# Row pieces of a streamed adjacency matrix loaded 4096 columns wide into paired places of one array

## The chip, the cores and the metric

One NeuronCore of a Trainium2 chip runs the whole kernel. The metric is the device time of one execution in microseconds; the median of three runs of the kernel before is 1019.53 us (1019.36 to 1020.8). The profile is of one execution of its own.

## The reference

One graph layer with a pre-norm and a residual, in float32, with N = 8192 nodes, 128 features and a dense 8192x8192 adjacency matrix (256 MiB):

```python
h = jnp.maximum(_layernorm(x, axis=-1), 0.0)
A_hat = adj + jnp.eye(N)
d_inv_sqrt = jnp.sum(A_hat, axis=1) ** (-0.5)
A_norm = d_inv_sqrt[:, None] * A_hat * d_inv_sqrt[None, :]
out = x + relu(A_norm @ (h @ W.T))
```

What matters for the order of the work: a row of A_hat can be used as a source of features only once the sum of that whole row is known, and that sum needs all 8192 columns. The matrix is far larger than the on-chip memory.

## The kernel before, in words

The 8192 nodes are cut into G = 16 strips of B = 512. adj is held in DRAM twice: as it is (adj), and block by block transposed (adj_t), where a 512x512 block is 1 MB that lies contiguous, 8 KB for each of 128 partitions. A block (strip i, column b) of adj_t serves the matmul of row strip i with the scaled features S of strip b, and, where it is a first load, also the row sums of strip i. Everything that is streamed goes into one of SLOTS = 19 places of 8 KB per partition (`slot0` to `slot18`).

There are three kinds of load. "first" is a block of adj_t that is both summed on VectorE (L679 to L691) and multiplied on TensorE (L833). "far" is a piece of whole rows of adj, 128 rows by up to 2048 columns (8 KB per partition), that is only summed, by one ScalarE activation with an accumulator (L627). "again" is a block of adj_t that lies in a region already summed as far, loaded later for its multiplication alone. For strip g the columns up to g+3 are taken as first loads, the G-1-(g+3) blocks of 512 columns beyond them as far pieces: L55 cuts that width into equal pieces of at most four blocks. Strips 0 to 11 have such a width, of 12 down to 1 blocks, each for four quarters of 128 rows: 96 far loads, of 4, 3, 2 and 1 blocks (40, 44, 8 and 4 of them).

Strips 0 to 7 get their scale factors quarter by quarter (PARTS): when the last far piece of a quarter is summed, VectorE folds the partial sums (L739, L743) and adds the near sum (L758), GpSimd raises it to the power -0.5 (L603), ScalarE scales the features of the quarter into S (L642), and only then may TensorE use them (the wait on s_ready ahead of L833). From strip 8 on the four quarters go in one. Until S of column b is there, a first block (i, b) loaded ahead of it stays in its place. The bands of three such columns past the diagonal hold about 1 + 2 + 3 + 4 = 10 places at a time.

The order is made on the host by `Plan`: it steps through time with set durations for every engine and for the DMA, picks the next load when its model of the DMA is free (L177), takes known blocks first while fewer than BACKLOG = 5 of them wait for TensorE (L193), and otherwise the near and far loads of the strip in turn. It picks the place that has been free longest (L210). The result is one timeline, of which each engine runs its own entries in order. SyncE issues every streamed load in the order of the plan (L533 to L545). Ahead of each it waits until the former user of the place has been summed and multiplied (`slot_free`, L501 to L508); a load behind a waiting one waits too.

Of the kernel before, what the change touches and what calls it, by code (L numbers as in the profile page):

```python
# [9 lines left out]
P = 128  # L10
SUB = 4
B = P * SUB
BANDS = (3,) * 16
SLOTS = 19
# [6 lines left out]
HELD = 1  # L21
POOL_S = 0
FOLD_FROM = 5
WARM_UNTIL = 0
OWN_FIRST = (1,) * 16
PARTS = (4,) * 8 + (1,) * 8
# [7 lines left out]
class Load:  # L34


    def __init__(self, kind, strip, column, part, columns):
        self.kind, self.strip, self.column, self.part, self.columns = kind, strip, column, part, columns
        self.block, self.summed = kind != "far", kind != "again"
        self.chunk = 0  # L40


class Plan:


    def __init__(self, G):
# [5 lines left out]
        far_left = []  # L52
        for g in range(G):
            wide = (G - 1 - last_kept[g])
            cuts = [c * wide // (-(-wide // SUB)) for c in range(-(-wide // SUB) + 1)] if wide else [0]  # L55
            self.far_chunks.append(len(cuts) - 1)
            row = []
            for a in range(SUB):
                for k in range(len(cuts) - 1):
                    r = Load("far", g, last_kept[g] + 1 + cuts[k], a, (cuts[k + 1] - cuts[k]) * B)  # L60
                    r.chunk = k
                    row.append(r)
            far_left.append(row)
# [8 lines left out]
        rows_total = len(in_order)  # L72
        unsummed = [0] * G
        rows_left = [rows_total] * G

        self.loads, self.blocks, self.sessions, self.slots, self.parked_rows = [], [], [], [], []
        events, later = [], []
# [2 lines left out]
        slot_busy = [None] * SLOTS  # L80
# [70 lines left out]
        while len(self.blocks) < G * rows_total or dve_jobs or act_jobs or pe_jobs or pool_jobs or holder:  # L151
            t += step
            assert t < 3000
            for x in [x for x in later if x[0] <= t]:
                later.remove(x)
                k = self.slots[x[1]]
                slot_busy[k].discard(x[2])
                if not slot_busy[k]:
                    slot_busy[k] = None
                    slot_free_at[k] = t  # L160
            for x in [x for x in flight if x[0] <= t]:
                flight.remove(x)
                n = x[1]
# [13 lines left out]
            if dma <= t and None in slot_busy:  # L177
                while g < G and not (near_left[g] or far_left[g]):
                    g += 1
                ahead = len({x[0] for x in units} | {x[0] for x in waiting if known(self.loads[x[0]].column)}) + sum(  # L180
                    self.loads[n].block and known(self.loads[n].column) for _, n in flight)
                r = None
                choice = [("first", h) for h in range(g, G if g >= G - 1 else G - 1)]
                choice += [("again", i) for i in range(min(g + 1, G))]
                if run in choice:
                    choice = [run] + choice
                for k, (kind, i) in enumerate(choice):
                    left = again_left[i] if kind == "again" else near_left[i]
                    usable = [b for b in left if known(b)]
                    if usable and ((kind, i) == run or len(usable) >= min(len(left), 1 if HELD and i in holder else LEAST[g])):  # L190
                        r = Load(kind, i, usable[0], 0, B)
                        break
                if not (r and (g == G or ahead < BACKLOG[g])):  # L193
                    fresh = [b for b in near_left[g] if not known(b)] if g < G else []
                    own = [b for b in near_left[g] if known(b)] if g < G else []
                    if g < G and far_left[g] and not (FAR_LAST[g] and (fresh or OWN_FIRST[g] and own)):
                        r = far_left[g][0]
                    elif g < G and far_left[g] and OWN_FIRST[g] and own and not fresh:
                        r = Load("first", g, own[0], 0, B)
                    elif fresh:  # L200
                        r = Load("first", g, fresh[0], 0, B)
                if r and r.block and not known(r.column) and slot_busy.count(None) < KEEP_FREE:
                    r = None
                if r:
                    left = {"far": far_left, "again": again_left, "first": near_left}[r.kind][r.strip]
                    left.remove(r if r.kind == "far" else r.column)
                    if r.block and known(r.column):
                        run = (r.kind, r.strip)
                    n = len(self.loads)
                    slot = min((k for k in range(SLOTS) if slot_busy[k] is None), key=lambda k: slot_free_at[k])  # L210
                    self.slots.append(slot)
                    put(t, "fetch", n)
                    dma = max(dma, t - step) + US_MB * r.columns / (4 * B if r.kind == "far" else B)
                    slot_busy[slot] = {k for k, on in (("multiply", r.block), ("sum", r.summed)) if on}
                    self.loads.append(r)
                    if r.block:
                        units_left[n] = len(self.parts[r.column])
                    if r.kind == "first":
                        unsummed[r.strip] += 1
                    flight.append((dma + US_LAND, n))  # L220
# [156 lines left out]
def gcn_kernel(nc, x, adj, adj_t, wT, out):  # L377
# [8 lines left out]
    with ctx:  # L386
# [12 lines left out]
        row_of = [s["row"] for s in plan.sessions]  # L399
        parked_rows = plan.parked_rows  # L400

        slot = [sb(f"slot{k}", [P, SUB, B]) for k in range(SLOTS)]
        S = sb("S", [P, G, SUB, D])
        parked = sb("parked", [P, len(parked_rows), B])
        halves = sb("halves", [P, 2, B])
# [66 lines left out]
        uses, former = [], []  # L472
        for n, k in enumerate(slots):
            uses.append(slots[:n].count(k))
            former.append(max((m for m in range(n) if slots[m] == k), default=None))
        far_no, half_no, block_no, eye_no = {}, {}, {}, {}
        total_no, degree_no, scale_no = {}, {}, {}
        row_adds = [0] * G
# [20 lines left out]
            eng.wait_ge(landed[slots[n]], 16 * (uses[n] + 1))  # L499

        def slot_free(eng, n):  # L501
            m = former[n]
            if m in far_no:
                eng.wait_ge(far_summed, far_no[m])
            if m in half_no:
                eng.wait_ge(halved, half_no[m])
            if m in block_no:
                eng.wait_ge(multiplied, block_no[m])  # L508

        def row_sums(g):  # L510

# [20 lines left out]
        def _(sp):  # L532
            for e in timeline:  # L533
                if e[0] == "fetch":
                    n = e[1]
                    r = loads[n]
                    if former[n] is not None:
                        slot_free(sp, n)
                    to = slot[slots[n]][:].rearrange("p t i -> p (t i)")
                    if r.block:  # L540
                        sp.dma_start(to, adj_t[r.strip, r.column]).then_inc(landed[slots[n]], 16)  # L541
                    else:
                        first = r.column * B
                        sp.dma_start(to[:, 0:r.columns], adj_rows[r.strip, r.part][:, first:first + r.columns]).then_inc(  # L544
                            landed[slots[n]], 16)  # L545


# [69 lines left out]
        def _(act):  # L617
            fins = 0
            for e in timeline:
                if e[0] == "sum":  # L620
# [2 lines left out]
                    there(act, n)  # L623
                    if r.strip >= 2:
                        act.wait_ge(far_total_ready, total_no[r.strip - 2])
                    piece = slot[slots[n]][:].rearrange("p t i -> p (t i)")[:, 0:r.columns]
                    nc.scalar.activation(piece, piece, ACT.Copy,  # L627
                                         accum_out=far_sums[:, r.strip % 2, r.part, r.chunk:r.chunk + 1]).then_inc(
                        far_summed, 1)
# [263 lines left out]
```

## Time and profile before

| | us or share |
|---|---|
| median of 3 runs | 1019.53 |
| profiled execution, its time | 1021.05 |
| profiled execution, its span | 1019.0 |
| TensorE matmul busy | 926.7 (91%) |
| VectorE busy | 571.8 (56%) |
| ScalarE busy | 232.1 (23%) |
| GpSimd busy | 154.6 (15%) |
| mean granted TensorE clock | 0.979 |
| moved by DMA | 363.39 MB, 357 GB/s over the span |

The profiled execution took 1021.05 us, 1.5 us more than the median of the runs; its span from the first to the last instruction is 1019.0 us, and 2.05 us lie around it. Busy shares are averages over stages that have different limits, so they are to be read beside the slices and the windows below. PE is TensorE, DVE VectorE, ACT ScalarE, POOL GpSimd, SP SyncE; a name with a q after it is an engine's sequencer. Idle time "<-X" was ended by X.

### The profile page before, as it was taken

How to read it: one execution, taken by the hardware profiler on the slowest of the kernel's cores; microseconds unless marked ns; L12 is line 12 of the kernel's file. 1: busy time of each engine (PE TensorE's matmuls, PEld its weight loads, DVE VectorE, ACT ScalarE, POOL GpSimd, SP SyncE). 2: the span in 40 equal slices, each digit the busy share in tenths (PEclk: the TensorE clock that was granted, in tenths of full speed). 3: DMA queues.
4: the chain of work that ended last, by engine and by line, in shares of the span. 5: the costliest groups of instructions: out<-in, count | busy, mean ns of one | idle time of the engine just before them, and what ended most of it. 6: DMA issues, size and time to landing. Idle time of an engine off the chain costs nothing.

```text
span 1019.0 us, 7763 instructions
## 1 busy us (share of the span) xinstructions
PE 926.7 (91%) x2238; PEld 416.7 (41%) x2238; DVE 571.8 (56%) x954; ACT 232.1 (23%) x400; POOL 154.6 (15%) x192
## 2 busy tenths in 40 slices
PE   0348998969999889999899999999999999999997
PEld 0013443423443334444344444444444544444444
DVE  4245984538969697788797898899501100000002
ACT  4653104471060504131312221110000100000001
POOL 2211100213012121302021132231000100000001
PEclk9978999979999999999989999999999999999999
DMA  9999999999999999999999999888888988898211
GB/s 382 422 420 419 422 420 420 420 419 420 421 421 420 420 422 413 422 403 422 422 418 391 392 371 364 321 311 315 308 319 307 350 313 317 309 325 306 85 32 62
DMA packets 54664, 363.39 MB, mean 357 GB/s; under 512 B 6416, under 2 KB 6416, under 8 KB 16736
## 3 DMA queue, kind: packets, MB, share of 16 engines
q1 hardware_dynamic: 50832, 350.51, 86.9%
q0 software_dynamic: 3792, 12.39, 3.3%
q8 instruction: 20, 0.33, 0.1%
q14 instruction: 20, 0.16, 0.0%
HBM read 358.68 MB, written 4.19 MB: 356 GB/s over the span
## 4 chain that ended last, share of the span: by engine, by line
PE 66%; DMA 21%; DVE 8%; issue 3%; ACT 1%; SPq 0%; POOL 0%; DVEq 0%; ACTq 0%
PE acc L833 65%; DMA slot<-adj 15%; DMA slot<-adj_t 7%; DVE halves L679 3%; DVE halves L683 2%; DVE S L687 2%; PE aux L871 1%; ACT slot L627 1%; SPq L544 0%; DVE stats L719 0%; SPq L541 0%; POOL factor L603 0%; DVE parked L778 0%; ACT xg L648 0%; PE aux L849 0%
## 5 line engine op out<-in xcount | busy, mean ns | idle before, releaser
L833 PE MATMUL acc<-slot,S 128*128 128x512 f32 x2048 | 908.7, 604 | 65.8 <-ACT S L642 44.4
L833 PEld LDWEIGHTS acc<-slot,S 128*128 128x128 f32 x2048 | 391.2, 193 | 560.8 <-issue 536.9
L679 DVE TENSOR_TENSOR halves<-slot 128x1024 f32<-128x1024 f32 x178 | 218.9, 1230 | 30.2 <-DMA slot<-adj_t 19.8
L627 ACT ACTIVATE slot<-slot 128x1536 f32<-128x1536 f32 (+3 forms) x96 | 152.4, 1587 | 246.5 <-DMA slot<-adj 246.2
L796 DVE TENSOR_TENSOR halves<-acc,parked 128x512 f32<-128x512 f32 x14 | 9.7, 692 | 206.5 <-PE acc L833 198.0
L687 DVE TENSOR_TENSOR S<-S,halves 128x512 f32<-128x512 f32 x162 | 114.9, 710 | 5.5
L683 DVE TENSOR_TENSOR halves<-halves 128x512 f32<-128x512 f32 x162 | 113.5, 701 | 5.6
L603 POOL TENSOR_TENSOR factor<-degree,minus_half 128x1 f32<-128x1 f32 (+1 forms) x40 | 36.4, 909 | 409.9 <-DVE degree L758 409.9
L655 ACT ACTIVATE aux<-aux,factor 128x128 f32<-128x128 f32 x60 | 16.7, 341 | 262.4 <-PE aux L871 262.4
L739 DVE TENSOR_REDUCE far_total<-far_sums 128x1 f32<-128x3 f32 (+2 forms) x36 | 5.6, 155 | 115.8 <-ACT slot L627 115.8
L648 ACT ACTIVATE xg<-xg,shift,rstd 128x128 f32<-128x128 f32 x64 | 26.3, 481 | 168.2 <-POOL shift L597 168.2
L571 POOL TENSOR_TENSOR slot<-slot,ident 128x128 f32<-128x128 f32 x64 | 55.7, 898 | 41.0 <-DVE halves L679 40.9
L594 POOL TENSOR_TENSOR rstd<-variance,minus_half 128x4 f32<-128x4 f32 x16 | 25.6, 1601 | 129.6 <-DVE variance L729 129.6
L642 ACT ACTIVATE S<-xg,factor 128x128 f32<-128x128 f32 x64 | 22.7, 391 | 93.7 <-POOL factor L603 93.7
L582 POOL DMA_DIRECT2D parked<-x x14 | 7.6, 542 | 207.3 <-DVE halves L796 207.3
L778 DVE TENSOR_TENSOR parked<-acc,parked 128x512 f32<-128x512 f32 x52 | 35.5, 686 | 1.0 <-PE acc L833 0.5
L764 DVE TENSOR_TENSOR parked<-aux,parked 128x512 f32<-128x512 f32 x13 | 9.0, 691 | 46.4 <-ACT aux L655 46.4
L854 PE MATMUL aux<-ones,S 128*128 128x1 f32 x40 | 6.5, 284 | 21.2 <-DVE S L687 21.2
L871 PEld LDWEIGHTS aux<-w_t,halves 128*128 128x128 f32 x120 | 15.8, 192 | 7.2 <-issue 7.2
L627 ACT ACTIVATION_READ_ACCUMULATOR slot<-slot 128x1 f32 x96 | 17.9, 187 | 0.0
L854 PEld LDWEIGHTS aux<-ones,S 128*128 128x128 f32 x40 | 6.7, 246 | 23.4 <-issue 23.4
L871 PE MATMUL aux<-w_t,halves 128*128 128x128 f32 x120 | 15.8, 275 | 0.0
(42 smaller groups left out, 125.7 us busy)
## 6 DMA issues: line engine op xcount, KB each, us to landing
slot<-adj_t SPq DMA_DIRECT2D x256, 1024.0 KB, 12.2
slot<-adj SPq DMA_DIRECT2D x40, 1024.0 KB, 17.3
slot<-adj SPq DMA_DIRECT2D x44, 768.0 KB, 13.6
xg<-x POOLq DMA_DIRECT2D x17, 256.0 KB, 6.6
slot<-adj SPq DMA_DIRECT2D x8, 512.0 KB, 9.0
parked<-x POOLq DMA_DIRECT2D x14, 256.0 KB, 4.2
out<-parked POOLq DMA_DIRECT2D x13, 256.0 KB, 4.0
slot<-adj SPq DMA_DIRECT2D x4, 256.0 KB, 5.6
```

The source lines that it names most:

```text
L571: last = nc.gpsimd.tensor_tensor(out=own, in0=own, in1=ident[:], op=ALU.add)
L594: nc.gpsimd.tensor_tensor(out=rstd[:], in0=variance[:], in1=minus_half[:], op=ALU.pow).then_inc(rstd_ready, 1)
L603: nc.gpsimd.tensor_tensor(out=factor[:, g, at], in0=degree[:, at], in1=minus_half[:, at], op=ALU.pow).then_inc(factor_ready, 1)
L627: nc.scalar.activation(piece, piece, ACT.Copy, accum_out=far_sums[:, r.strip % 2, r.part, r.chunk:r.chunk + 1]).then_inc(far_summed, 1)
L642: nc.scalar.activation(S[:, g, s, :], xg[:, s, :], ACT.Copy, scale=factor[:, g, s:s + 1]).then_inc(s_ready, 1)
L648: nc.scalar.activation(xg[:, s, :], xg[:, s, :], ACT.Relu, bias=shift[:, s:s + 1], scale=rstd[:, s:s + 1]).then_inc(relu_done, 1)
L679: nc.vector.tensor_tensor(out=halves[:], in0=slot[slots[n]][:, 0:2], in1=slot[slots[n]][:, 2:4], op=ALU.add).then_inc(halved, 1)
L683: nc.vector.tensor_tensor(out=halves[:, 0], in0=halves[:, 0], in1=halves[:, 1], op=ALU.add).then_inc(folded, 1)
L687: nc.vector.tensor_tensor(out=row_sums(g), in0=row_sums(g), in1=halves[:, 0], op=ALU.add).then_inc(row_added, 1)
L778: nc.vector.tensor_tensor(out=home, in0=acc[s["bank"]][:], in1=home, op=ALU.add).then_inc(merged_ready, 1)
L833: last = nc.tensor.matmul(acc[s["bank"]][:], S[:, r.column, t, :], slot[slots[n]][:, t], start=k == s["begin"] and t == part[0], stop=k == ...
L871: nc.tensor.matmul(projection(fins, s), total[:, s * P:(s + 1) * P], w_t[:], start=True, stop=True).then_inc(projected, 1)
```

## The change

Far pieces become up to WIDE * SUB = 8 blocks wide: 4096 columns, 16 KB per partition. The width of a strip is cut greedily: 12 becomes 8 + 4 (before 4 + 4 + 4), 11 becomes 8 + 3 (before 3 + 4 + 4), 10 becomes 8 + 2, 9 becomes 8 + 1, and 8, 7, 6 and 5 become one piece (before two); 4 and less stay one piece. That makes 64 far loads of the 96. A piece over 2048 columns takes two places, an even one and the odd one behind it, and its DMA and its activation go over both. The 19 places become slices of one array, so that neighbours are contiguous. The planner takes the pair whose later place has been free longest, and for a load of one place prefers one whose neighbour is in use. If there is no free pair for the load that is next, it issues nothing in that step. A wide load waits for the former users of both places, and both come free together after its sum.

```diff
+WIDE = 2
+        self.places = 2 if kind == "far" and columns > SUB * B else 1
...
-            cuts = [c * wide // (-(-wide // SUB)) for c in range(-(-wide // SUB) + 1)] if wide else [0]
+            cuts = sorted({min(c * WIDE * SUB, wide) for c in range(wide + 1)})
...
+        def free_places(count):
+
+            if count == 2:
+                pairs = [k for k in range(0, SLOTS - 1, 2) if slot_busy[k] is None and slot_busy[k + 1] is None]
+                return min(pairs, key=lambda k: max(slot_free_at[k], slot_free_at[k + 1]), default=None)
+            alone = [k for k in range(SLOTS) if slot_busy[k] is None and not (
+                k ^ 1 < SLOTS and slot_busy[k ^ 1] is None)]
+            return min(alone or [k for k in range(SLOTS) if slot_busy[k] is None], key=lambda k: slot_free_at[k],
+                       default=None)
...
                 if not slot_busy[k]:
-                    slot_busy[k] = None
-                    slot_free_at[k] = t
+                    for k in range(k, k + self.loads[x[1]].places):
+                        slot_busy[k] = None
+                        slot_free_at[k] = t
...
+                if r and free_places(r.places) is None:
+                    r = None
...
-                    slot = min((k for k in range(SLOTS) if slot_busy[k] is None), key=lambda k: slot_free_at[k])
+                    slot = free_places(r.places)
...
+                    if r.places == 2:
+                        slot_busy[slot + 1] = slot_busy[slot]
...
-        slot = [sb(f"slot{k}", [P, SUB, B]) for k in range(SLOTS)]
+        slots_all = sb("slots", [P, SLOTS, SUB, B])
+        slot = [slots_all[:, k] for k in range(SLOTS)]
...
-            former.append(max((m for m in range(n) if slots[m] == k), default=None))
+            former.append([])
+            for place in range(k, k + loads[n].places):
+                former[n] += [m for m in range(n) if slots[m] <= place < slots[m] + loads[m].places][-1:]
...
         def slot_free(eng, n):
-            m = former[n]
-            if m in far_no:
...
+            for m in former[n]:
+                if m in far_no:
+                    eng.wait_ge(far_summed, far_no[m])
...
+        def row_piece(n):
+
+            k = slots[n]
+            return slots_all[:, k:k + loads[n].places].rearrange("p k t i -> p (k t i)")[:, 0:loads[n].columns]
...
-                        sp.dma_start(to[:, 0:r.columns], adj_rows[r.strip, r.part][:, first:first + r.columns]).then_inc(
+                        sp.dma_start(row_piece(n), adj_rows[r.strip, r.part][:, first:first + r.columns]).then_inc(
...
-                    piece = slot[slots[n]][:].rearrange("p t i -> p (t i)")[:, 0:r.columns]
+                    piece = row_piece(n)
```

## Rows read from the trace of the kernel before

**Rows 1.** The page, span in 40 slices of 25.5 us: busy tenths, then GB/s.

```profile
PE   0348998969999889999899999999999999999997
DMA  9999999999999999999999999888888988898211
GB/s 382 422 420 419 422 420 420 420 419 420 421 421 420 420 422 413 422 403 422 422 418 391 392 371 364 321 311 315 308 319 307 350 313 317 309 325 306 85 32 62
```

**Rows 2.** Windows: stretch, then PE, PEld, DVE, ACT, POOL busy, clock, DMA share, GB/s.

```profile
0.00:95.00 95.00, 34.59 (x62) 14.09 (x63) 36.09 (x80) 52.69 (x65) 19.86 (x32) 0.91 0.99 410
95.00:235.00 140.00, 127.89 (x297) 56.73 (x297) 93.93 (x142) 51.28 (x78) 20.18 (x22) 0.95 1.01 420
235.00:505.00 270.00, 259.00 (x608) 113.85 (x607) 222.25 (x363) 73.01 (x107) 46.22 (x50) 0.99 1.01 418
505.00:510.35 5.35, 1.89 (x5) 0.60 (x4) 3.04 (x6) 2.54 (x4) 2.54 (x2) 0.90 1.00 418
...
510.35:1012.00 501.65, 501.65 (x1259) 230.09 (x1260) 213.91 (x356) 50.40 (x139) 65.23 (x86) 0.99 0.81 299
510.00:517.00 7.00, 6.65 (x9) 2.90 (x10) 5.87 (x8) 1.08 (x4) 4.33 (x5) 0.56 1.02 422
```

**Rows 3.** Chain that ended last, 485 to 520 us: start, us, what.

```profile
489.80 15.19 DMA slot<-adj
...
505.06 1.77 issue
...
507.81 1.97 POOL factor L603
...
510.35 9.98 PE acc L833 x16
```

**Rows 4.** DMA queues, 210 to 230 us, then 264 to 284 us.

```profile
q1 hardware_dynamic: 1483, 8.38, 101.8%
...
q1 hardware_dynamic: 1158, 8.44, 101.3%
```

**Rows 5.** The page, DMA queues over the whole span: packets, MB, share of 16 engines.

```profile
q1 hardware_dynamic: 50832, 350.51, 86.9%
...
q8 instruction: 20, 0.33, 0.1%
```

**Rows 6.** Groups of instructions, shapes kept apart: the far sums on ScalarE.

```profile
L627 ACT ACTIVATE slot<-slot 128x2048 f32<-128x2048 f32 x40 | 76.3, 1909 | 74.0 <-DMA slot<-adj 74.0
L627 ACT ACTIVATE slot<-slot 128x1536 f32<-128x1536 f32 x44 | 65.1, 1480 | 126.2 <-DMA slot<-adj 126.0
...
L627 ACT ACTIVATION_READ_ACCUMULATOR slot<-slot 128x1 f32 x96 | 17.9, 187 | 0.0
L627 ACT ACTIVATE slot<-slot 128x1024 f32<-128x1024 f32 x8 | 8.4, 1051 | 38.5 <-DMA slot<-adj 38.4
...
L627 ACT ACTIVATE slot<-slot 128x512 f32<-128x512 f32 x4 | 2.5, 630 | 7.8 <-DMA slot<-adj 7.8
```

**Rows 7.** Waits of TensorE for scaled features, over the whole span: us, times, longest.

```profile
PE acc L833 <- ACT S L642: 44.4, 13, 7.3
```

**Rows 8.** L544, issue to landing, in strips 2, 3, 4, 5, 6, 7.

```profile
L544 SPq DMA_DIRECT2D slot<-adj x12: 327/328/328, 127.2 to 172.6; - x12
DMA to landing us min/median/max: 12.3/14.5/20.5
...
L544 SPq DMA_DIRECT2D slot<-adj x12: 327/328/431, 190.3 to 214.9; - x12
DMA to landing us min/median/max: 13.2/15.1/19.6
...
L544 SPq DMA_DIRECT2D slot<-adj x8: 327/328/388, 264.9 to 287.4; - x8
DMA to landing us min/median/max: 10.8/12.8/15.5
...
L544 SPq DMA_DIRECT2D slot<-adj x8: 328/328/328, 313.8 to 340.7; - x8
DMA to landing us min/median/max: 11.0/13.7/22.3
...
L544 SPq DMA_DIRECT2D slot<-adj x8: 327/328/394, 379.3 to 398.5; - x8
DMA to landing us min/median/max: 7.8/11.0/15.7
...
L544 SPq DMA_DIRECT2D slot<-adj x8: 327/328/328, 434.7 to 450.9; - x8
DMA to landing us min/median/max: 7.9/9.2/12.6
```

**Rows 9.** L544 over the whole span, issue to landing.

```profile
DMA to landing us min/median/max: 2.7/14.2/30.0
```

**Rows 10.** Chain that ended last: eight matmul records, one block, at full clock.

```profile
792.38 3.44 PE acc L833 x8
```

**Rows 11.** Waits of SyncE's queue over the whole span: us, times, longest.

```profile
SPq L508 <- PE acc L833: 428.5, 157, 9.6
...
SPq L541 <- ACT slot L627: 79.3, 55, 3.7
...
SPq L544 <- ACT slot L627: 44.4, 21, 4.6
SPq L544 <- DVE halves L679: 25.4, 17, 3.8
```

**Rows 12.** Windows, 440 to 460 us, columns as in Rows 2.

```profile
440.00:460.00 20.00, 20.00 (x48) 8.91 (x47) 15.73 (x27) 9.97 (x17) 2.57 (x3) 1.00 1.01 399
```

More of the change, by code:

```diff
@@ L74, in __init__ @@
         rows_left = [rows_total] * G
+        assert WIDE == 2
+        def free_places(count):
[6 more added lines that the diff above has]
+                       default=None)
         self.loads, self.blocks, self.sessions, self.slots, self.parked_rows = [], [], [], [], []
@@ L501, in slot_free @@
         def slot_free(eng, n):
-            m = former[n]
-            if m in far_no:
[L504 to L508, printed above, removed]
+            for m in former[n]:
+                if m in far_no:
+                    eng.wait_ge(far_summed, far_no[m])
+                if m in half_no:
+                    eng.wait_ge(halved, half_no[m])
+                if m in block_no:
+                    eng.wait_ge(multiplied, block_no[m])
+        def row_piece(n):
+            k = slots[n]
+            return slots_all[:, k:k + loads[n].places].rearrange("p k t i -> p (k t i)")[:, 0:loads[n].columns]
         def row_sums(g):
@@ L536, in _ @@
                     r = loads[n]
-                    if former[n] is not None:
-                        slot_free(sp, n)
-                    to = slot[slots[n]][:].rearrange("p t i -> p (t i)")
+                    slot_free(sp, n)
+                    to = slot[slots[n]].rearrange("p t i -> p (t i)")
                     if r.block:
```

## The prediction

> **What bounds the kernel now.** I read the slices of the page first. The DMA runs at 403 to 422 GB/s from the second slice to the twentieth or so and falls to some 315 GB/s afterwards, while TensorE is at 9 tenths from the fifth slice on nearly everywhere [rows 1]. So there are two regimes, and the windows put the border between them at 510 us. Up to 505 us the DMA share is 0.99 to 1.02; TensorE is busy 34.6 of the first 95 us, 127.9 of the next 140 and 259.0 of the next 270. From 510.35 to 1012 us it is busy for the whole 501.65 us and the DMA moves only 299 GB/s [rows 2]. What lies behind 510 us is thus TensorE work that a faster DMA can't shorten, and the time can only change through TensorE's idle time before: 60.4 us in the first 95, then 12.1, 11.0 and 3.5 us. Behind a stall comes a second price: from 510 to 517 us the granted clock is 0.56, between the levels of 1.2 and 2.4 GHz, after 3.5 us without a matmul [rows 2]. A mean of 0.44 of full speed over 7 us is 3.1 us of lost work.
>
> The chain of waits tells what ends the last stall. The last far piece of strip 8 is issued at 489.80, lands 15.19 us later, is summed by ScalarE, and its factor goes through GpSimd (1.97 us) to S and to the matmul at 510.35 [rows 3]. So the DMA-paced arrival of far pieces sets the border, and the sum behind the last one comes on top.
>
> **DMA packets.** The change moves the same bytes in other packets. Two windows of 20 us with a saturated queue give the price of one: 1483 packets with 8.38 MB against 1158 with 8.44 MB [rows 4]. In each, 16 engines have 320 us. Taking packets times a plus MB times b as 320 in both, 325 a = 0.06 b, and with b about 37 us per MB a is 7 ns; the MB are rounded, so it is an estimate with an uncertainty of some 2 ns. Before, 96 far loads of 128 rows give 12288 packets. If a row of 16 KB becomes one packet, 64 loads give 8192. With 16 completion packets for each of the 32 loads less, 4096 + 512 = 4608 packets fall away of the 50832 [rows 5], 288 for each engine, times 7 ns: 2.0 us. All of it lies ahead of 505 us, since only strips 0 to 7 change. That packets of 16 KB exist is seen on another queue: 20 packets with 0.33 MB [rows 5]. If the issuing queue cuts at 8 KB, only the 512 small ones fall away, 0.2 us. I take 2.0, as the other queue's packets are the nearest rows; the ends are 0.2 and 2.6 (9 ns).
>
> The Trainium skill (DMA: Bandwidth & Descriptors, section Why small descriptors are slow) gives a fixed cost of about 3 cycles of the engine's 32-byte bus for each packet. By that, 8 KB are 256 + 3 cycles, the overhead is 1.2% of a packet, some 3.6 ns, and the saving would be an estimated 1.0 us; the two windows give about twice the price, and the sum goes by them.
>
> **ScalarE's sums.** The sum of 2048 columns takes 1909 ns, of 1536 columns 1480, so a column costs 0.838 ns and reading the accumulator 187 ns [rows 6]. That makes 3.63, 3.20, 2.77 and 2.34 us for 8, 7, 6 and 5 blocks, an estimate from the slope, each plus 0.19. In busy time the change saves: 32 times a fixed 0.19 and a read of 0.19 are 12 us. They are worth nothing, since ScalarE is at 23% and waits for landings before nearly each sum (74.0 and 126.0 us of idle before the two large forms [rows 6]).
>
> What counts is the delay from the last byte of a quarter to its last sum. One block of columns (256 KB) needs 0.62 us at 420 GB/s. Before, the last piece is summed at once: 1.91 + 0.19 = 2.10 us behind its landing (1.67 for three blocks). After, strip 0 has 8 then 4: the 8 land 2.50 us before the 4 and are done at 3.82 - 2.50 = 1.32, then the 4 need 2.10, so 3.42, or 1.3 us later. Strip 1 (8 + 3): 3.82 - 1.87 + 1.67 = 3.62, 1.5 later. Strip 2 (8 + 2): 3.82 - 1.25 + 1.24 = 3.81, 1.7 later. Strip 3 (8 + 1): 3.82 - 0.62 + 0.82 = 4.02, 2.35 later. Strips 4 to 7, one piece, end 3.82, 3.39, 2.96 and 2.53 us behind the landing: 1.7, 1.3, 1.3 and 0.9 later. Strips 8 to 11 are unchanged. The sum over eight strips is 12.1 us if each delay is exposed. TensorE waited 13 times for S, 44.4 us in all [rows 7], so many are exposed where they occur, but work pushed behind a stall fills the next one. The last stall, 3.5 us at 505 to 510 [rows 2], hangs on strip 8, whose piece stays at 2048 columns, and it soaks up what is pushed toward it: with 2.0 us gone by the DMA, 1.5 us of cover are left. I take 0.5 us, with 0 and 12.1 as the ends.
>
> **Places.** This is the term that I trust least. The change gives no new place, but asks for two at once, and holds the first half of a pair longer: by the landing of the second half (up to 2.5 us) and by the longer sum (1.7 us), together 4.2 us. It also has to wait for the second place of the pair. TensorE frees a place with each block, 3.44 us [rows 10], and the queue's waits show that SyncE stands in front of places nearly all the time, 428.5 us for multiplied blocks and 44.4 and 25.4 us ahead of the row pieces themselves [rows 11]. Everything else on SyncE is queued behind such a wait: also the first and again blocks that feed VectorE and TensorE.
>
> The cover is what is already issued. A piece that finds the DMA free needs its bytes plus about 2.1 us (the fastest far load, 2.7 us for 256 KB [rows 9], less 0.6), so 4.6 us for 1 MB and 4.0 for 768 KB. Against the shortest landings of strips 4 to 7, 10.8, 11.0, 7.8 and 7.9 us [rows 8], the lead is 6.2, 6.4, 3.8 and 3.9 us. The two prices, 3.44 and 4.2, make 7.6 us: 1.4, 1.2, 3.8 and 3.7 us are uncovered at the worst moment. By the medians of strips 6 and 7 (11.0 and 9.2) it is 0.6 and 2.4. That the cover is thin there is also seen in the only low window, 399 GB/s at 440 to 460 us, in strip 7 [rows 12]. Strips 0 and 1 have most of the places still free, and strips 2 and 3 longer leads. So: 3 us by the medians, 10.1 by the minima; I take 5. The lower end is nothing: a gain from fewer waits is excluded, as no wait is removed and no place added. The upper end is below, as a rival.
>
> **The order itself.** The host lays all loads, parkings and merges anew, since a missing pair stops the planner's issue and a wide piece moves its clock by two steps. No row shows that order. What it can bring is bounded by TensorE's idle time between 95 and 510 us, 12.1 + 11.0 + 3.5 = 26.6 us [rows 2]; what it can cost is of the same kind. I take nothing and widen the range.
>
> **The sum.** -2.0 (packets) + 0.5 (sums) + 5 (places) + 0 (order) = +3.5 us on the profiled 1021.05, so 1024.5; that execution stands 1.5 us above the median, so the forecast is 1023.0 us.
>
> **Rivals.** A, faster: the leads cover every pair and S of strip 8 comes 2.0 us earlier. The last stall shrinks from 3.5 to 1.5 us, and the 3.1 us of slow clock behind it go too: 1019.5 - 5.1 = 1014.4 us. For it speaks the DMA share of 1.01 in the long windows; against it the thin leads of strips 6 and 7.
>
> B, no change: 2.0 us saved and the same given back by sums and places, 1019.5 us, within 0.2% (1017.5 to 1021.6), which is about what a measurement of this kernel can tell from no change.
>
> C, slower by starved places, the rival on the far side. Held blocks sit scattered over the pairs, so three of the four wide pieces of each strip from 2 to 7 wait for a further release: 10.3 us per strip against leads of about 7.7 and 9.2 (strips 2 and 3, from landings of at least 12.3 and 13.2 us [rows 8]), 6.2, 6.4, 3.8 and 3.9: 2.6 + 1.1 + 4.1 + 3.9 + 6.5 + 6.4 = 24.6, so 1019.5 - 2.0 + 24.6 = 1042 us. It decides from the second wait in a strip on.
>
> D, slower by late sums: all eight delays stay exposed, 12.1 - 2.0, so 1029.6 us. It decides where ScalarE's sum and not the landing is the last in the chain ahead of S. The Trainium skill (Perfetto Trace Analysis, section Optimizing Scalar/DVE Operations) advises the opposite of this edit for an engine that isn't saturated but causes bubbles elsewhere: break its instructions up so that work completes sooner. By that rule the time would be that of D.
>
> E, the change doesn't do what it says: rows are cut at 8 KB in the queue. Then the packets are worth 0.2 us and the time is 1.8 us above each of the others; it is in the chances below.
>
> **Chances.** Forecast (slower by little) 0.34, A 0.30, B 0.20, C 0.08, D 0.08. Faster by over 0.2%: 0.30; within: 0.20; slower: 0.34 + 0.08 + 0.08 = 0.50. The likeliest case alone is 1021.6 to 1029. The 8 in 10 range takes in A with 3 us more for the order (1011), and D with 4 us more (1034); C is left out.
>
> **What would show it.** Packets: queue q1 of the changed kernel has 46224 of them (50320 if cut), and the rate in saturated far windows rises from 419 to 422 or above. Sums: a form of 4096 columns at about 3.63 us, and the last sum of a quarter of strips 0 to 3 some 3.4 to 4.0 us behind its landing. Places: more and longer waits of SyncE ahead of L544's loads, landings in strips 6 and 7 down toward 5 to 7 us, slices with less than 410 GB/s before 505 us. The result: the time at which TensorE becomes busy for good, 510.35 us now, and its idle time before. I am wrong if the DMA stays at 420 GB/s through strips 6 and 7, or if the planner's new order shifts TensorE's idle time by more than all the terms together.

## The result and the profile after

The changed kernel takes 1054.74 us (median of 4 runs, 1053.25 to 1057.85), the kernel before 1020.16 on the same chip: a ratio of 1.0344, interval 1.0327 to 1.036. I had forecast 1023.0 with a range to 1034; the time lies 20.7 us above the range, and above the 1042 us of rival C too. The sign was right, the size was off by a factor of ten.

The page of the changed kernel, busy tenths and GB/s in 40 slices (of 26.3 us here), then its DMA queue q1; it answers to [rows 1, 5]:

```profile
PE   0248999769998879898999999999999999999997
DMA  9999998999999788999999999988888988888301
GB/s 385 424 427 374 405 423 360 423 423 419 405 394 381 293 365 335 385 424 371 378 422 389 394 364 424 338 319 311 304 328 300 333 327 318 310 314 320 109 29 62
...
q1 hardware_dynamic: 46224, 350.51, 84.5%
```

The packets are the 46224 that 16 KB rows give, so the change does what it says (rival E is out). But the steady 420 GB/s is gone: ten of the slices from the fourth to the twentieth are below 400. The windows of the changed kernel, columns as in [rows 2]:

```profile
0.00:95.00 95.00, 32.64 (x54) 13.10 (x55) 36.00 (x80) 50.13 (x49) 18.55 (x32) 0.86 0.98 406
95.00:235.00 140.00, 122.82 (x288) 54.17 (x287) 90.00 (x135) 44.05 (x56) 17.40 (x20) 0.95 0.98 404
235.00:505.00 270.00, 245.94 (x547) 106.47 (x546) 203.03 (x329) 67.08 (x72) 42.79 (x51) 0.94 0.93 378
505.00:600.00 95.00, 92.98 (x217) 41.09 (x216) 72.94 (x125) 20.18 (x32) 15.49 (x17) 0.98 0.98 393
...
643.00:1046.00 403.00, 402.70 (x1033) 186.14 (x1032) 128.62 (x209) 27.49 (x89) 40.08 (x58) 1.00 0.76 277
```

From 235 to 505 us the DMA moves 378 GB/s against 418 before [rows 2], and TensorE is busy for good from about 643 us, not from 510. The border says where the waiting ends, not how much there is: TensorE is idle for 24.1 us between 235 and 505 us against 11.0 before, and for only 4.3 us between 510 and 643. The spans differ by 33.6 us (1052.6 against 1019.0). Of that, 21.2 us are TensorE's idle time (113.5 against 92.3, span less busy time) and 12.4 us are longer matmuls (939.1 against 926.7) at a mean clock of 0.964 instead of 0.979.

Where a gap comes from is seen in strip 6. The changed kernel's windows of 5 us, then the waits of SyncE's queue from 405 to 430 us:

```profile
410.00:415.00 5.00, 5.00 (x13) 2.13 (x13) 4.83 (x6) 0.00 (x0) 0.00 (x0) 1.00 1.02 427
415.00:420.00 5.00, 5.00 (x13) 2.24 (x12) 4.66 (x7) 2.07 (x1) 0.00 (x0) 1.00 0.19 81
420.00:425.00 5.00, 5.00 (x13) 2.25 (x12) 3.63 (x8) 1.19 (x3) 0.54 (x1) 1.00 0.66 226
```

```profile
SPq L527 <- ACT slots L654: 13.5, 1, 13.5
SPq L571 <- PE acc L860: 6.3, 1, 6.3
```

SyncE stood 13.5 us until a wide sum was done (a wait inside `slot_free`) and 6.3 us until a block's last matmul, with nothing issued behind; the queue ran dry and the DMA fell to 81 GB/s. The plan shows whose sum it was. The first two row pieces of strip 6 are loads directly behind one another and have the same pair, places 12 and 13, so the second can't be issued before the first has landed and been summed. The first one's issue and landing, then its sum:

```profile
L571 SPq DMA_DIRECT2D slots<-adj x1: 327/327/327, 407.0 to 407.0; - x1
DMA to landing us min/median/max: 10.9/10.9/10.9
```

```profile
417.93 2.77 ACT L654 ACTIVATE slots<-slots 128x3072 f32<-128x3072 f32 x1 [25.67 <-DMA slots<-adj]
```

10.9 us to land and 2.8 us to sum are the 13.5 us of waiting, but for 0.2. The same happens in strip 5, whose first two pieces share places 4 and 5.

It is no longer strips 6 and 7 alone: the page of the changed kernel shows how little is queued anywhere. Its DMA issues (size, median us from issue to landing), and then L571, the row pieces of strip 7, which answers to [rows 8]:

```profile
slots<-adj_t SPq DMA_DIRECT2D x256, 1024.0 KB, 7.6
slots<-adj SPq DMA_DIRECT2D x20, 2048.0 KB, 14.6
```

```profile
L571 SPq DMA_DIRECT2D slots<-adj x4: 328/328/372, 464.8 to 480.7; - x4
DMA to landing us min/median/max: 5.5/9.1/12.9
```

The 256 transposed blocks, which the change doesn't touch, land 7.6 us after their issue; the page of the kernel before has:

```profile
slot<-adj_t SPq DMA_DIRECT2D x256, 1024.0 KB, 12.2
```

So two things happen: the time from issue to landing of the loads of one place fell by over a third (by the 4.6 us of the prediction for a load that finds the DMA free, an estimate, their median lead went from 7.6 to 3.0 us), and wide loads wait for pairs. The experiments take them apart.

### The profile page after: what moved, and what is told of

The parts are those of the page before. It is cut to its first block, busy times and chain, and to the rows that moved or that the text cites. A ratio compares the mean times of both kernels' runs of the same rounds, so it can differ in the third digit from the quotient of the medians.

```text
span 1052.6 us, 7655 instructions
## 1 busy us (share of the span) xinstructions
PE 939.1 (89%) x2238; PEld 419.9 (40%) x2238; DVE 570.3 (54%) x951; ACT 223.9 (21%) x336; POOL 148.2 (14%) x192
## 3 DMA queue, kind: packets, MB, share of 16 engines
q1 hardware_dynamic: 46224, 350.51, 84.5%
## 4 chain that ended last, share of the span: by engine, by line
PE 67%; DMA 22%; issue 5%; DVE 2%; ACT 2%; SPq 1%; POOL 0%; DVEq 0%; ACTq 0%
PE acc L860 66%; DMA slots<-adj 19%; DMA slots<-adj_t 4%; PE aux L898 1%; DVE halves L706 1%; ACT slots L654 1%; SPq L568 0%; DVE halves L710 0%; SPq L571 0%; DVE S L714 0%; POOL factor L630 0%; ACT S L669 0%; ACT aux L682 0%; DVE near_total L739 0%; PE aux L876 0%
## 5 line engine op out<-in xcount | busy, mean ns | idle before, releaser
L860 PE MATMUL acc<-slots,S 128*128 128x512 f32 x2048 | 921.8, 610 | 85.9 <-ACT S L669 66.0
L860 PEld LDWEIGHTS acc<-slots,S 128*128 128x128 f32 x2048 | 395.3, 195 | 589.8 <-issue 568.1
L706 DVE TENSOR_TENSOR halves<-slots 128x1024 f32<-128x1024 f32 x178 | 218.6, 1228 | 65.5 <-DMA slots<-adj_t 55.5
L654 ACT ACTIVATE slots<-slots 128x4096 f32<-128x4096 f32 (+7 forms) x64 | 145.9, 2280 | 269.0 <-DMA slots<-adj 268.8
L675 ACT ACTIVATE xg<-xg,shift,rstd 128x128 f32<-128x128 f32 x64 | 26.3, 482 | 177.6 <-POOL shift L624 177.6
L766 DVE TENSOR_REDUCE far_total<-far_sums 128x1 f32<-128x2 f32 (+2 forms) x36 | 5.5, 152 | 103.7 <-ACT slots L654 103.7
L598 POOL TENSOR_TENSOR slots<-slots,ident 128x128 f32<-128x128 f32 x64 | 54.3, 877 | 37.2 <-DVE halves L706 37.2
L621 POOL TENSOR_TENSOR rstd<-variance,minus_half 128x4 f32<-128x4 f32 x16 | 21.1, 1320 | 129.6 <-DVE variance L756 129.6
L739 DVE COPY near_total<-aux 32x4 f32<-32x4 f32 x44 | 6.9, 157 | 16.8 <-PE aux L876 16.2
L746 DVE BATCH_NORM_STATS2 stats<-xg 128x6 f32<-128x128 f32 x64 | 13.9, 279 | 2.0 <-DMA xg<-x 2.0
```

What stands on the lines that cost most here:

```text
L598: last = nc.gpsimd.tensor_tensor(out=own, in0=own, in1=ident[:], op=ALU.add)
L621: nc.gpsimd.tensor_tensor(out=rstd[:], in0=variance[:], in1=minus_half[:], op=ALU.pow).then_inc(rstd_ready, 1)
L654: nc.scalar.activation(piece, piece, ACT.Copy, accum_out=far_sums[:, r.strip % 2, r.part, r.chunk:r.chunk + 1]).then_inc(far_summed, 1)
L675: nc.scalar.activation(xg[:, s, :], xg[:, s, :], ACT.Relu, bias=shift[:, s:s + 1], scale=rstd[:, s:s + 1]).then_inc(relu_done, 1)
L706: nc.vector.tensor_tensor(out=halves[:], in0=slot[slots[n]][:, 0:2], in1=slot[slots[n]][:, 2:4], op=ALU.add).then_inc(halved, 1)
L860: last = nc.tensor.matmul(acc[s["bank"]][:], S[:, r.column, t, :], slot[slots[n]][:, t], start=k == s["begin"] and t == part[0], stop=k == ...
```

## The experiments

**Halves.** The order and the places are those of the changed kernel; behind the plan each wide load is split.

```diff
+            for half in range(2):
+                h = Load("far", r.strip, r.column + half * SUB, r.part, r.columns - SUB * B if half else SUB * B)
...
+                slots.append(self.slots[n] + half)
```

> The planner's order and places are those of the changed kernel, but each wide piece is then split into two loads of up to 2048 columns, each with its own DMA, its own wait for its own place, its own sum and its own release. Theory P (the loss comes from waiting for two places at once and from holding both until one long sum is done): most of the 34 us comes back, 1023 to 1035 us. Theory O (the loss lies in the planner's new order and its choice of places): it stays at 1046 to 1056 us. In the trace P wants the DMA windows between 235 and 505 us back above 410 GB/s (378 in the changed kernel).

Measured: 1042.51 us, ratio 1.021 (1.0191 to 1.0228). So 12.2 us of the 34.6 come from one load that waits for two places and frees both after one sum (its single DMA is priced by the next run); 22 us are left. The truth lies between P and O, and my windows for P were missed: 387 GB/s from 235 to 505 us.

```profile
235.00:505.00 270.00, 252.43 (x570) 109.15 (x570) 210.65 (x348) 67.17 (x102) 44.16 (x52) 0.96 0.96 387
```

**Two DMAs for a wide piece.**

```diff
-                        sp.dma_start(row_piece(n), adj_rows[r.strip, r.part][:, first:first + r.columns]).then_inc(
+                        for c in range(0, r.columns, SUB * B):
+                            end = min(c + SUB * B, r.columns)
+                            sp.dma_start(row_piece(n)[:, c:end], ...).then_inc(landed[slots[n]], 16)
```

> The changed kernel, each wide piece fetched by two DMAs of 8 KB per partition issued back to back behind the same wait; places, order and the one long sum are unchanged. It takes away only the 16 KB packets and the smaller number of loads. If packets are worth what I worked out (2.0 us), it is 1 to 4 us slower than the changed kernel, 1055.5 to 1059; if they are worth nothing, the same within 1 us. If fewer and larger DMAs were the cause of the loss (a queue that starves on 2 MB loads), it would be 10 us faster or more.

Measured: 1055.99 us (1053.99 to 1059.41), 1.25 us above the changed kernel, which lies inside the spread of both. The size of the DMAs is not what costs, and the packets are worth little.

**17 places.**

```diff
-SLOTS = 19
+SLOTS = 17
```

> The kernel before with 17 places where it has 19, nothing else; the planner's own model of the time rises by 2 us. It measures the price of places by themselves. Theory P holds that the leads of strips 4 to 7 are thin and a pair costs about two places: 1030 to 1045 us. If two places fewer cost under 5 us (up to 1025 us), scarcity as such is not the cause and it must be the coupling of two places in one load.

Measured: 1028.7 us, ratio 1.0083 (1.0067 to 1.0098), slightly below what I expected of P. Two places less cost 8.5 us and lower the median landing of the transposed blocks from 12.2 to 9.2 us. Scarcity is a real price, but two places of it explain a quarter of the loss.

**Late sums.**

```diff
+                    if r.strip < 8 and r.chunk == plan.far_chunks[r.strip] - 1:
+                        nc.scalar.activation(piece, piece, ACT.Copy).then_inc(passed, 1)
...
+                        act.wait_ge(passed, passes)
```

> The kernel before, with a further activation of the same size ahead of the last far sum of each quarter in strips 0 to 7 (32 of them, about 1.5 to 2 us each): the factors of these strips come that much later, and their places too, but there are no pairs and the order is unchanged. Theory L (late sums cost the time, 12 us if all are exposed): 1030 to 1036 us. By the forecast, where the last stall soaks them up: 1019.5 to 1023 us.

Measured: 1019.76 us, ratio 0.9993 (0.9984 to 1.0002): nothing, as forecast. TensorE's waits in this run and its window at the old border show where the delay goes:

```profile
PE acc L838 <- ACT S L647: 51.5, 16, 7.4
```

```profile
505.00:520.00 15.00, 14.52 (x35) 6.25 (x34) 10.93 (x15) 3.31 (x7) 6.52 (x6) 1.00 1.02 422
```

TensorE waits 7.1 us more for S in all [rows 7], but the last stall of 3.5 us [rows 2] has shrunk to half a microsecond and the granted clock of these 15 us is 1.00: by my reading the work pushed back fills it. Rival D is out for a kernel that keeps its places; the delays were not tested inside the changed kernel.

**Free places.** As the halves, but each load gets the place that is free longest.

```diff
+        def oldest(n):
+            free = [k for k in range(SLOTS) if free_at[k] <= self.issued[n]]
+            k = min(free, key=lambda k: free_at[k])
...
```

> As the run with halves (1042.5 us): the order of loads of the changed kernel, each wide piece as two loads of up to 2048 columns. In addition every load gets the place that has been free longest in the planner's model, whether it has a free neighbour or not. If the 22 us that the halves still cost come from the choice of places (a few pairs in rotation while single free places are left unused), it falls to 1020 to 1028 us. If they come from the sequence of loads and of TensorE's blocks itself, which the planner laid out with 19 us of waiting for pairs in it, it stays at 1036 to 1044.

Measured: 1019.88 us, ratio 0.999 (0.9981 to 0.9999). The whole 22.6 us came from which place a load gets. This run and the halves have the same loads in the same order, so the sequence of loads and of TensorE's blocks is innocent: the planner laid it out with 19 us of stops, and it runs as fast as the one before once SyncE may run ahead. The windows are back, and so is the lead:

```profile
235.00:505.00 270.00, 262.46 (x612) 114.94 (x611) 223.78 (x365) 72.03 (x107) 44.75 (x52) 0.99 1.01 416
```

```profile
slots<-adj_t SPq DMA_DIRECT2D x256, 1024.0 KB, 11.9
```

**The order of before with wide loads.** The first two pieces of each quarter of strips 0 to 7 are merged behind the plan, at the place of the first.

```diff
+            if n in first:
+                w = Load("far", r.strip, r.column, r.part, r.columns + self.loads[first[n]].columns)
+                k = min(range(0, SLOTS - 1, 2), key=lambda k: (max(free_at[k], free_at[k + 1], now), ...))
```

> The opposite of the halves: the order is that of the kernel before (laid out with narrow pieces), then in strips 0 to 7 the first two pieces of each quarter are merged into one wide load at the place of the first one, in a pair of neighbouring places, with one sum. 32 wide loads as in the changed kernel, but for strips 1 to 3, where they are 7, 6 and 6 blocks wide and the rest 4, 4 and 3. If a wide load by itself costs what the difference of the changed kernel and its halves says (12 us) and the rest is the order, 1028 to 1036 us. If without the planner's stops wide loads cost nothing, 1018 to 1021; if they are the main cost, above 1042.

Measured: 1065.9 us, ratio 1.0444 (1.0427 to 1.0461): the third of my cases, above 1042, and by far. My reading then, order 22 and wide loads 12, was wrong: a sequence laid out without regard to pairs is even slower under them.

```profile
235.00:505.00 270.00, 234.41 (x520) 100.79 (x519) 194.47 (x319) 62.18 (x68) 44.68 (x48) 0.94 0.89 359
```

The run used the neighbour rule too. Its price by wide loads is read against the run with the rule alone, below, which has the same order, the same rule and no wide piece.

**A block where no pair is free.**

```diff
+                    for kind, i in choice:
+                        left = again_left[i] if kind == "again" else near_left[i]
+                        usable = [b for b in left if known(b)]
+                        if usable and slot_busy.count(None) >= 2:
+                            r = Load(kind, i, usable[0], 0, B)
...
```

> The changed kernel, but where no pair is free for a wide piece the planner loads a block whose column is known instead of issuing nothing (if two places are free). The planner's waits for pairs fall from 19.0 us to 0.8 us and its own time from 1042.5 to 1028.3. If the planner's stops are what costs the 22 us, the time falls by about as much as its model, 14 us, to 1036 to 1044; if the stops are harmless, it stays at 1050 or above.

Measured: 1032.45 us, ratio 1.012 (1.0087 to 1.0152): 22.3 us back for 14 us in the planner's own time, more than I had expected. The order of the loads is another than in the changed kernel, as blocks fill the stops. So under the constraint of pairs the planner's stops do cost, and a wide piece that is not asked for while no pair is free costs less than one that blocks the queue.

**Wide pieces in strips 0 and 1 only.**

```diff
-            cuts = sorted({min(c * WIDE * SUB, wide) for c in range(wide + 1)})
+            if g in (0, 1):
+                cuts = sorted({min(c * WIDE * SUB, wide) for c in range(wide + 1)})
...
```

> Wide pieces only in strips 0 and 1, where most places are still free; strips 2 to 11 are cut as before. The planner never waits for a pair, 8 loads and about 1100 packets are gone, worth 0.5 us at 7 ns each. Theory P: no loss here, 1018.5 to 1021 us. If wide sums or wide DMAs hurt by themselves, 1022 or more.

Measured: 1032.2 us, ratio 1.0108 (1.0089 to 1.0127). Theory P falls here as a whole explanation: 11 us are lost though the planner never waits for a pair. What is left of the change beyond strip 1 is the rule for single places, and the landing of the transposed blocks is at 7.9 us. That suggests theory R, which the expectation of the next run states.

**The rule alone.** The condition above with an empty tuple: no wide piece anywhere.

```diff
-            if g in (0, 1):
+            if g in ():
```

> No wide piece at all: the changed kernel with the row pieces cut as before (352 loads, up to 2048 columns). What is left of the change is the rule for a load of one place: prefer a free place whose neighbour is in use over the one that has been free longest. Theory R (this rule hands out places that have only just come free, so SyncE waits longer ahead of each load and the DMA has less queued): most of the 11 us of the run with wide pieces in strips 0 and 1 only, 1026 to 1034 us, and a median of 7 to 9 us from issue to landing for the transposed blocks, where the kernel before has 12.2. Theory W (wide loads themselves are the cost): 1019 to 1021 us and a median of about 12.

Measured: 1039.89 us, ratio 1.0197 (1.0176 to 1.0219), more than I expected. The page and a window of this run:

```profile
slots<-adj_t SPq DMA_DIRECT2D x256, 1024.0 KB, 7.7
```

```profile
100.00:125.00 25.00, 25.00 (x59) 11.02 (x58) 20.43 (x32) 4.24 (x9) 4.78 (x6) 1.00 0.93 348
```

No pair, no wide sum, the same 352 loads as before in the same order, and yet 19.9 us. Only the choice among free places differs, so the rule that was to keep pairs together costs 19.9 us by itself. How much of the 34.6 us of the change is due to it can't be read from this, since the parts don't add up: where wide pieces stand in strips 0 and 1 it costs 11 to 12 us (1032.2 us against the 1020.0 of the next run, on another chip), and from the changed kernel the fallback alone takes 22.3 us away, though the rule is still in it.

Against this run the order of before with wide loads (1065.9 us) is 25 to 26 us slower. Order and rule are the same and the planner never stops in either, so there the merged wide loads are the cost: each waits for two places, and its second piece is fetched earlier than in the order of before.

**Strips 0 and 1 wide, the old rule.**

```diff
-            alone = [k for k in range(SLOTS) if slot_busy[k] is None and not (
-                k ^ 1 < SLOTS and slot_busy[k ^ 1] is None)]
-            return min(alone or [k for k in range(SLOTS) if slot_busy[k] is None], key=lambda k: slot_free_at[k],
+            return min([k for k in range(SLOTS) if slot_busy[k] is None], key=lambda k: slot_free_at[k],
```

> Wide pieces in strips 0 and 1 only, and a load of one place takes again the place that has been free longest. Against the same with the neighbour rule (1032.2 us). Theory R: 1018.5 to 1021.5 us, the kernel before less at most 0.5 us for packets, with a median landing of about 12 us. Theory W: it stays at 1028 or above.

Measured: 1020.01 us, ratio 1.0002 (0.9993 to 1.0011), against 1032.2 with the rule. Landing is at 12.6 us, and 421 and 418 GB/s stand in the windows from 25 to 235 and to 505 us. Wide loads in strips 0 and 1, where most places are still free, cost nothing and gain nothing that can be measured.

**All wide, three amends.** The old rule for single places, the fallback of above, and

```diff
-                pairs = [k for k in range(0, SLOTS - 1, 2) if slot_busy[k] is None and slot_busy[k + 1] is None]
+                pairs = [k for k in range(0, SLOTS - 1) if slot_busy[k] is None and slot_busy[k + 1] is None]
```

> All wide pieces of the change, with three amends in the planner: a single place is the one free longest, a pair may start at an odd place, and a known block is loaded where no pair is free. The planner's own time is 1026.2 us (1042.5 in the changed kernel) and its waits for pairs 1.3 us. If the rule and the stops were all that cost, it comes to within a few us of the planner's time, 1020 to 1028. If holding two places until one long sum still costs 12 us as between the changed kernel and its halves, 1030 to 1040.

Measured: 1023.45 us, ratio 1.0034 (1.0022 to 1.0046), with all 64 far loads as in the change. That is what wide loads cost once lead and stops are mended: 3.5 us. Two edits were made at once here, the old rule and pairs at any place, and no run separates them; together they take some 9 us off the run with the fallback. The last wide loads, the 1280 KB ones of strip 7, are still issued late: they land 7.9 us after their issue.

```profile
slots<-adj_t SPq DMA_DIRECT2D x256, 1024.0 KB, 11.3
...
slots<-adj SPq DMA_DIRECT2D x4, 1280.0 KB, 7.9
```

**The old rule alone.** The change with only the edit on `alone`.

> The changed kernel with one edit: a load of one place takes the one that has been free longest, so free places end up scattered over the pairs. The planner waits 55.4 us for pairs instead of 19.0, and its own time rises from 1042.5 to 1078.3. If the rule costs by its lack of lead and the stops by their length, the two go against each other: 11 us less for the rule, up to 36 more for the stops, 1055 to 1085. Below 1050 the stops would be harmless.

Measured: 1076.43 us, ratio 1.0559 (1.0538 to 1.058). The window from 235 to 505 us of this run:

```profile
235.00:505.00 270.00, 227.64 (x508) 98.05 (x508) 190.15 (x309) 63.29 (x66) 36.91 (x43) 0.95 0.86 351
```

So the rule has its reason: without it the planner finds fewer free pairs, stops for 55.4 us, and the time is 21.7 us above that of the change. In strip 4 of its plan all four row pieces have the same pair, places 12 and 13, and each waits for the one before. The change had two ways to lose and picked the smaller.

The runs side by side; the landing is the median of the 256 transposed blocks on each page:

| kernel | us | landing, us | stops of the planner, us |
|---|---|---|---|
| before | 1020.2 | 12.2 | 0 |
| late sums | 1019.8 | 11.6 | 0 |
| halves, free places | 1019.9 | 11.9 | 19.0, without effect |
| strips 0 and 1 wide, old rule | 1020.0 | 12.6 | 0 |
| all wide, mended | 1023.5 | 11.3 | 1.3 |
| 17 places | 1028.7 | 9.2 | 0 |
| strips 0 and 1 wide | 1032.2 | 7.9 | 0 |
| fallback | 1032.5 | 7.9 | 0.8 |
| rule only | 1039.9 | 7.7 | 0 |
| halves | 1042.5 | 7.7 | 19.0 |
| changed kernel | 1054.7 | 7.6 | 19.0 |
| two DMAs for a wide piece | 1056.0 | 7.7 | 19.0 |
| order of before, wide loads | 1065.9 | 7.7 | 0 |
| old rule only | 1076.4 | 11.2 | 55.4 |

A short landing goes with every loss of over 4 us but the last, and long stops with the last: there are two mechanisms, places that have only just come free, and wide loads that have to wait for a pair. The planner's own time separates them. With the old rule two runs with wide loads come out 1.9 and 2.8 us below it (1076.4 against 1078.3, 1023.5 against 1026.2), so there the stops are in the time as planned. With the neighbour rule the changed kernel lies 12.2 us above it (1054.7 against 1042.5) and the fallback 4.2 us (1032.5 against 1028.3). A likely reason, which no run tests, is that a place free for long absorbs what the planner's clock gets wrong, and one just freed does not.

The table also shows what it can't explain. At a landing of 7.7 to 7.9 us times lie between 1032 and 1066, so the median is a sign and no measure. Why the rule costs more without wide pieces in strips 0 and 1 (1039.9) than with them (1032.2) stays open.

## Why the prediction was wrong

**What bounds the kernel** held. The time moved with TensorE's idle time ahead of the border, the border moved from 510 to 643 us, and behind it TensorE is busy for 402.70 of 403 us. The second price, the clock behind a stall, was named and is 12.4 us of the 33.6 in the spans.

**DMA packets.** The count was right (46224), the price was too high, and its stated uncertainty of 2 ns too small. From 25 to 50 us, where both kernels keep the queue full, q1 of before and of after read:

```profile
q1 hardware_dynamic: 1447, 10.54, 101.3%
```

```profile
q1 hardware_dynamic: 1152, 10.56, 100.5%
```

295 packets less for 0.02 MB more in 25 us of 16 engines (37.9 us per MB) make 2.6 ns for a packet, not 7; the rounding to 0.01 MB leaves 1 to 4. The saving is 0.7 us by that, and 1.25 us by the run with two DMAs. The Trainium skill (DMA: Bandwidth & Descriptors, section Why small descriptors are slow) led to an estimate of 3.6 ns and 1.0 us, and these rows agree with it better than with mine, which hung on the last digit of two numbers.

**ScalarE's sums.** The slope held: the profile after has 3617 ns for 4096 columns against 3.63 us. That delays of a quarter's factors are soaked up by the last stall was right; 32 delays of 1.5 to 2 us cost nothing measurable. The Trainium skill (Perfetto Trace Analysis, section Optimizing Scalar/DVE Operations) advises to break up the instructions of an engine that is not saturated but causes bubbles elsewhere. By the run with late sums (ratio 0.9993) longer sums cost nothing on the kernel before, so no time is seen there that shorter ones could win back. That shorter sums free a place earlier may be a part of the 12.2 us of the halves, which no run separates.

**Places.** This is where it failed, in two steps. The first is the sentence on the lead: "The cover is what is already issued", with the leads of strips 4 to 7 read from the trace of before. I took these leads as given and charged pairs against them. But a lead is the age of the place that a load gets, and the change sets that age anew for every load, by its preference for a place whose neighbour is in use. I had described the rule in the section on the change and gave it no term. It costs 19.9 us by itself. The second is the size of the pair term: 5 us taken, 10.1 by the shortest landings. I priced the wait for a pair at one release of TensorE, 3.44 us, and 4.2 us of longer holding, 7.6 us in all. The plan also gives one pair to two wide loads in a row, and then the wait is the landing and the sum of the first, 13.5 us in strip 6, with an empty queue behind it. In the changed kernel splitting the wide loads gives 12.2 us, and under the order of before merging them costs 25 to 26 us. In the mended kernel, where leads are long and blocks fill the stops, all wide loads together cost 3.5. So the 5 us would have been about right for a kernel that had kept its leads and did not stop.

**The order itself.** "I take nothing" was right for the sequence: with free places it is as good as the old one (1019.9). It was wrong for what the sequence does under pairs. A stop of the planner is harmless where SyncE can run ahead of it; where a wide load has to have its pair it goes with a real wait. Letting the planner load a known block in place of each stop gave 22.3 us. The prediction named this as a sign of being wrong (an order that shifts the idle time by more than all the terms together) and gave it no price.

**The rivals.** C had the right place, starved places, and came nearest with 1042 us. Its price came from leads of before and from strips 2 to 7 alone, with 3.44 us for each further wait, so it too missed the rule that shortens all leads and the pairs given twice in a row. Its chance of 0.08 was far too low for a term of which I wrote that I trusted it least.

## What to carry to other kernels

A pool of buffers is also the depth of the DMA queue: each load can be issued as early as its buffer came free, so a rule that picks the buffer is a rule for prefetch. With loads of one buffer each, "free longest" is worth 20 us of 1020 here over "fits best"; with loads of two, "free longest" alone was 21.7 us worse, because it left no pairs. Look in the order for a load that needs the buffer of the load just before it: the queue is empty while it waits. Before enlarging a unit in such a pool, read the median from issue to landing of all loads, also of those that the change leaves alone, and ask what the new allocation does to it. In this kernel, where the DMA already ran at 420 GB/s with 8 KB rows, there was about one microsecond to gain from 16 KB rows and a whole queue to lose.

## What the runs showed of the hardware

The gain from packets of 16 KB over 8 KB was smaller than I expected: 1.25 us in 1055 for 4096 data packets and 512 completions, within the spread of the runs.

Queue q1 kept 420 and 412 GB/s from 25 to 235 and from 235 to 505 us with blocks landing 9.2 us after their issue (17 places), but fell to 392 and 405 GB/s in the same windows at 7.7 us (the rule only):

```profile
25.00:235.00 210.00, 159.04 (x349) 67.77 (x350) 117.36 (x194) 94.31 (x132) 32.80 (x37) 0.94 1.01 420
235.00:505.00 270.00, 259.43 (x604) 113.56 (x603) 222.59 (x363) 70.95 (x105) 46.03 (x50) 0.99 1.00 412
```

```profile
25.00:235.00 210.00, 152.87 (x324) 64.41 (x325) 113.20 (x184) 84.11 (x117) 27.64 (x33) 0.90 0.98 392
235.00:505.00 270.00, 254.03 (x584) 110.69 (x583) 211.35 (x352) 77.64 (x117) 48.01 (x54) 0.98 1.00 405
```

A load of 1 MB that finds the DMA free needs about 4.6 us by my estimate from [rows 9]. At 7.7 us that leaves some 3 us at the median, and single waits of SyncE are longer (13.8 us at most ahead of a row piece in the run with the rule only, 6.2 us with 17 places). The median doesn't decide it alone: with the fallback the blocks land 7.9 us after their issue, and the same windows have 413 and 417 GB/s.
